# Expert routing in one piece, and the decay scan behind the third key tap: a recurrent layer on eight cores

## The chip, the cores and the metric

The kernel runs on one Trainium2 chip, on eight cores at once. No core talks to another. The time is the device time of the slowest core, in microseconds (us); the figure given for a kernel is the median of several runs. Each core has five engines that run side by side and wait for each other through semaphores: TensorE (PE; its weight loads are PEld), VectorE (DVE), ScalarE (ACT), GpSimd (POOL) and SyncE (SP, which here only issues transfers).

## The reference

```python
xn = layernorm(x)                                  # x: 4 x 512 x 256
mixed = silu(causal_conv4(xn @ W_qkv))             # 16 heads, q, k, v of 128 each
q, k = l2norm(q) * 128**-0.5, l2norm(k)
beta = sigmoid(xn @ W_b);  g = -exp(A_log) * softplus(xn @ W_a + dt_bias)
# gated delta rule, token by token, per head, state S of 128 x 128:
S = S * exp(g_t);  delta = (v_t - k_t @ S) * beta_t
S = S + outer(k_t, delta);  o_t = q_t @ S
o = rmsnorm(o * silu(xn @ W_z)) * norm_weight;  s = o @ W_out
# experts: 8 with 176 hidden columns, the two best of each token, and a shared one of 352
scores = softmax(xn @ gate_w);  top-2 weights -> comb (tokens x 8)
ffn = sum_e comb_e * ((silu(xn @ Wg_e) * (xn @ Wu_e)) @ Wd_e) + shared(xn)
out = x + s * silu(ffn)
```

## The kernel before

Each core owns 256 tokens of one sequence and looks at a window of 512, in four chunks of 128 (`NCH`). The recurrence is done chunkwise: for each head the triangular system of a chunk is formed from the products of its keys ("grams"), masked with the decay of the head, and inverted. The 32x32 blocks on the diagonals of eight heads are inverted together on VectorE (`invert`, the elimination), so each group of eight heads must have stored its masked grams before the elimination of that group can start.

The order of the work is written out by hand in steps `t`, each of six slots. `A_AT_STEP` places stage A (project, convolve, form the grams) of heads 0 to 7 in steps 0 to 7 and of heads 8 to 15 in steps 11 to 18. Within a step `a0`, `a1`, `a2` are the heads whose keys are projected for the next step, which are convolved now, and whose grams are formed now; so a head passes through three steps. Stage C (solve, state, output) of the heads runs from step 13 on, beside stage A of the later ones. Steps 8 to 10 hold the first elimination and most of the 14 tiles of the experts; three tiles (`early`) start in steps 5, 6 and 7.

What VectorE does in a step of stage A, in its program order before the change: `decay(a2)`, a running product along 512 tokens of the decay rows (L1157); the first two key taps of `a1` (L1151, 128x511 and 128x510); in slot 1 the third key tap (128x509), then `norms(a2)` and `factors(a2)` (L1164 to L1179); in slots 1 to 3 the three query taps (128x256), the masked grams (`masked`, L1185 for chunks 0 and 1, L1189 for chunks 2 and 3); in slot 4 the two value taps (128x511, 128x510), with the last masked gram between them. A tap reads its projection in PSUM, so the order of the taps also says when a bank becomes free:

```python
if j == VAL:
    pe.wait_ge(S["tap_k"], 3 * a + 3)      # values go into the bank of the keys
elif a and j == KEY:
    pe.wait_ge(S["tap_q"], 3 * a)          # keys into the bank of the last queries
```

The keys of the next head are projected in slot 5, behind the fourth gram, and that gram waits for the third masked one (`pe.wait_ge(S["bp"], NCH * a + PRE + 1)`). ScalarE applies the first tap (`tap0`, L886) and, for the values, the fourth (L892) ahead of VectorE's taps; SiLU is L911. GpSimd adds the fourth value tap (L1563) when the second value tap is done, then forms the low half of the next weights (`split`, L1487), both from and to SBUF. The decay rows of a head come by a transfer from a scratch tensor (L317) that SyncE issues a step earlier; SyncE also stores the masked grams (L334), reads back the diagonal blocks (L344) and loads the experts' weights (L310).

The routing of the tokens (`route(i)`, L1307 to L1328) is 16 tiny operations of VectorE, each waiting for the one before. `ROUTE_AT` placed them behind the second value tap of steps 0, 1 and 2: five, five and six. `COMB_STEP`, one more than the last step in that table, is the step in which TensorE turns the result round (two transposes, L790) and ScalarE copies it (L1086); SyncE stores it one step later (L404) and fetches the first rows for the experts two steps later (L330).

Of the kernel before, what the change touches and what calls it, by code (L numbers as in the profile page):

```python
# [53 lines left out]
C_AT_STEP = {}  # L54
TICK_AT = {part: {} for part in ("up", "gate", "hidden", "weigh", "down")}
ELIM_AT = {}
ROUTE_AT = {0: range(0, 5), 1: range(5, 10), 2: range(10, 16)}
COMB_STEP = max(ROUTE_AT) + 1
SLOTS = 6

# [90 lines left out]
def unit(n):  # L151
    return slice(NCH * n, NCH * n + NCH)
# [30 lines left out]
def program(nc, ctx, D):  # L183
# [108 lines left out]
    def heads_of_a(t):  # L292

        return A_AT_STEP.get(t + 1), A_AT_STEP.get(t), A_AT_STEP.get(t - 1)

    def heads_of_c(t):

        return (C_AT_STEP.get(t + 1),) + tuple(STAGE[name].get(t) for name in ("p0", "p1", "f0", "f1", "yq", "yh"))

    def live(n):  # L300
        return n is not None

    with nc.Block() as block:
# [830 lines left out]
        def _(dve):  # L1134
# [19 lines left out]
            def decay(a):  # L1154

                dve.wait_ge(S["eb"][a % 2], 16 * (a // 2) + 16)
                nc.vector.tensor_tensor_scan(out=E[:, a % 2], data0=E[:, a % 2], data1=ident4[:], initial=0.0,  # L1157
                                             op0=ALU.mult, op1=ALU.add).then_inc(S["sc"], 1)

            def norms(a):  # L1160

                r = unit(a)
                dve.wait_ge(S["sk"], a + 1)
                nc.vector.tensor_scalar(bb[:, r], ssk[:, r], EPS_L2, None, ALU.add).then_inc(S["b1"], 1)  # L1164
                nc.vector.tensor_scalar(kk[:, r], ssk[:, r], EPS_L2, None, ALU.add).then_inc(S["k1"], 1)
# [35 lines left out]
            def residual_f(n, c):  # L1201
                dve.wait_ge(S[f"ks_f{c}"], n + 1)
                if n:
                    dve.wait_ge(S[f"solve_f{c}"], n)
                i = NCH * n + PRE + c
                nc.vector.scalar_tensor_tensor(out=RF[:, c], in0=keyed(f_bank(n, c)), scalar=ncum[:, i:i + 1],
                                               in1=slot(n, V_AT + P * (PRE + c), P), op0=ALU.mult,
                                               op1=ALU.add).then_inc(S[f"r_f{c}"], 1)
# [76 lines left out]
            def slot_end(t, s):  # L1285
                if (t, s) in ELIM_AT:
                    invert(*ELIM_AT[t, s])
                m = TICK_AT["hidden"].get((t, s))
                if live(m):

                    dve.wait_ge(S["sg"], m + 1)
                    if m >= 2:
                        dve.wait_ge(S["md"], m - 1)
                    nc.vector.tensor_tensor(H[:, m % 2], B_e[m % 2][:, OWN:2 * OWN], SG[:, m % 2],  # L1294
                                            ALU.mult).then_inc(S["hp"], 1)
# [90 lines left out]
            for t in range(TAIL):  # L1386
                a0, a1, a2 = heads_of_a(t)
                up, p, p1, f, f1, yq, yh = heads_of_c(t)
                if live(a2):
                    decay(a2)  # L1390
                if live(f):
                    residual_f(f, 0)
                if live(a1):
                    conv(a1, KEY, 1)
                    conv(a1, KEY, 2)
                slot_end(t, 0)

                if live(p):
                    state_p(p, 0)
                if live(a1):  # L1400
                    conv(a1, KEY, 3)
                if live(a2):
                    norms(a2)
                    factors(a2, 0)
                slot_end(t, 1)

                if live(a1):
                    conv(a1, QRY, 1)
                if live(a2):
                    factors(a2, 1)  # L1410
                if live(p1):
                    residual_p(p1)
                if live(f):
                    state_f(f)
                if live(a1):
                    conv(a1, QRY, 2)
                if live(a2):
                    factors(a2, 2)
                    masked(a2, 0)
                    masked(a2, 1)  # L1420
                if live(yq):
                    norm(yq)
                slot_end(t, 2)

                if live(a1):
                    conv(a1, QRY, 3)
                if live(f1):
                    residual_f(f1, 1)
                if live(a2):
                    masked(a2, 2)  # L1430
                slot_end(t, 3)

                if live(a1):
                    conv(a1, VAL, 1)
                if live(p1):
                    state_p(p1, 1)
                if live(a2):
                    masked(a2, 3)
                if live(a1):
                    conv(a1, VAL, 2)  # L1440
                for i in ROUTE_AT.get(t, ()):
                    route(i)
                slot_end(t, 4)

                if live(f1):
                    gated(f1, 0)
                    gated(f1, 1)
                slot_end(t, 5)
# [159 lines left out]
```

## Time and profile before

| what | before |
|---|---|
| median of 3 runs | 382.7 us (381.35 to 385.32) |
| the profiled execution | 384.06 us; span of its slowest core (core 7) 382.3 us |
| spans of the eight cores | 370.6 to 382.3 us |
| busy share on core 7 | PE 81%, DVE 66%, ACT 53%, POOL 43% |
| mean granted TensorE clock, core 7 | 0.905 of full speed |

The profile is of one execution, on the core that took longest. An engine counts as busy only while an instruction runs; waiting is not busy. In the page's costliest groups a row reads: line, engine, operation, output and inputs, their shapes, the count, then busy time and mean ns of one, and the idle time of that engine just before, with what ended most of it. In the order of time a row reads: start in us, duration in us, engine, line, operation, and in square brackets the idle time ahead of it with its releaser. The chain of waits is followed back from the last instruction: at each step to what released it.

### The profile page before, as it was taken

To read this page: it belongs to the slowest core of one execution; us is meant where nothing else is said; L and a number is where in the kernel's file an instruction comes from. 1 tells how busy PE (TensorE), PEld (TensorE's weight loads), DVE (VectorE), ACT (ScalarE), POOL (GpSimd) and SP (SyncE) were. 2 spreads that over 40 slices of the span, in tenths; PEclk is the share of its full clock that TensorE was granted. 3 is DMA by queue.
4 is the path that set the end of the run, shared out by engine and by line. 5 is a ranking of instruction groups with operands and counts; after the bars stand their busy time and mean duration, and the time that the engine had idled before them with its cause. 6 is when DMAs were issued, how large, how long until landed. Compare 5 with 4: busy or idle time off the path is not lost.

```text
span 382.3 us, 7548 instructions; the slowest of 8 cores (370.6 to 382.3 us)
## 1 busy us (share of the span) xinstructions
PE 309.2 (81%) x2372; PEld 253.4 (66%) x2372; DVE 251.3 (66%) x757; ACT 200.8 (53%) x653; POOL 163.3 (43%) x190
## 2 busy tenths in 40 slices
PE   5655675798967478868899999978879899999994
PEld 5634563676745357755788788656768887878873
DVE  4759787998952679659787779852698332233441
ACT  2345754977650011158878878763434344645542
POOL 4505654995962143409676569663000021111232
PEclk9858986999988699989999999965789989999999
DMA  6524367556654556854756375353413221210011
GB/s 144 175 27 106 51 137 113 94 91 157 141 74 92 138 141 150 195 81 99 95 84 128 105 96 79 66 88 83 92 49 125 53 53 42 42 26 15 15 42 42
DMA packets 50727, 34.67 MB, mean 91 GB/s; under 512 B 28152, under 2 KB 45184, under 8 KB 50688
## 3 DMA queue, kind: packets, MB, share of 16 engines
q1 hardware_dynamic: 48992, 27.64, 39.0%
q0 software_dynamic: 1120, 5.51, 4.1%
q10 hardware_dynamic: 576, 1.05, 1.1%
q8 instruction: 19, 0.31, 0.3%
q14 instruction: 20, 0.16, 0.2%
HBM read 27.55 MB, written 6.63 MB: 89 GB/s over the span
## 4 chain that ended last, share of the span: by engine, by line
PE 35%; DVE 30%; DMA 11%; ACT 9%; issue 8%; SPq 5%; POOL 1%; ACTq 0%; DVEq 0%; POOLq 0%
DVE conv L1151 9%; PE bank L467 7%; DMA masked_scratch<-big 5%; DVE inv_col L1279 5%; DVE elim L1272 4%; PE bank L667 3%; ACT junk L860 2%; DVE decay L1157 2%; PE bank L507 2%; PE bank L546 2%; PE bank L552 2%; PE bank L626 2%; PE bank L577 2%; PE bank L681 2%; SPq L344 2%
## 5 line engine op out<-in xcount | busy, mean ns | idle before, releaser
L1151 DVE SCALAR_TENSOR_TENSOR conv<-bank,conv_w,conv 128x256 f32<-128x256 f32 (+3 forms) x128 | 82.0, 642 | 22.3 <-ACT tap L892 14.1
L467 PE MATMUL bank<-xh,w_lo 128*128 128x512 f32 (+1 forms) x96 | 42.1, 439 | 21.3 <-DVE conv L1151 21.3
L1555 POOL TENSOR_TENSOR rs<-rs,half 128x2 f32<-128x2 f32 x16 | 13.9, 868 | 94.3 <-DVE rs L1248 94.3
L886 ACT ACTIVATE conv<-bank,conv_w 128x512 f32<-128x512 f32 (+1 forms) x48 | 29.5, 617 | 25.5 <-PE bank L467 23.4
L467 PEld LDWEIGHTS bank<-xh,w_lo 128*128 128x128 f32 x96 | 19.7, 205 | 27.3 <-DVE conv L1151 24.4
L467 PE MATMUL bank<-xl,w_hi 128*128 128x512 f32 (+1 forms) x96 | 37.1, 387 | 0.0
L467 PE MATMUL bank<-xh,w_hi 128*128 128x512 f32 (+1 forms) x96 | 37.1, 386 | 0.0
L507 PE MATMUL bank<-big 128*128 128x128 f32 (+1 forms) x128 | 30.4, 363 | 7.1 <-DVE big L1189 4.7
L1563 POOL TENSOR_TENSOR conv<-conv,tap 128x509 f32<-128x509 f32 x16 | 25.7, 1609 | 24.3 <-DVE conv L1151 24.3
L1272 DVE TENSOR_TENSOR elim<-blocks,inv_col 128x110 f32<-128x110 f32 (+35 forms) x122 | 26.8, 259 | 13.7 <-DMA blocks<-masked_scratch 7.2
L681 PE MATMUL bank<-xnT,moe_w 128*128 128x256 f32 x112 | 29.9, 417 | 2.1 <-DMA moe_w<-in_moe_w 2.1
L1487 POOL TENSOR_TENSOR w_lo<-w_raw,w_hi 128x768 fp32r<-128x768 f32 x16 | 29.0, 1815 | 5.8 <-ACT w_hi L875 5.8
L1279 DVE TENSOR_TENSOR inv_col<-inv_col,elim 128x110 f32<-128x110 f32 (+35 forms) x122 | 28.2, 270 | 0.1
L681 PEld LDWEIGHTS bank<-xnT,moe_w 128*128 128x128 f32 x112 | 23.6, 211 | 6.5 <-DMA moe_w<-in_moe_w 2.5
L999 ACT ACTIVATE y_col<-bank 128x256 f32<-128x256 f32 x14 | 5.4, 384 | 41.2 <-PE bank L681 41.2
L1157 DVE TENSOR_TENSOR_SCAN decay<-decay,ident 128x512 f32<-128x512 f32 x16 | 23.9, 1495 | 3.4 <-DMA decay<-eg_rows_scratch 3.4
L507 PEld LDWEIGHTS bank<-big 128*128 128x128 f32 x128 | 18.5, 206 | 11.1 <-issue 6.4
L691 PE MATMUL bank<-moe_w,o_gated 128*128 128x256 f32 x56 | 16.7, 428 | 10.0 <-POOL o_gated L1503 9.0
L1503 POOL TENSOR_TENSOR o_gated<-o_gated,moe_comb 128x256 f32<-128x256 f32 x11 | 11.3, 1027 | 31.3 <-DVE o_gated L1294 16.0
L1549 POOL TENSOR_TENSOR big<-big,cum 128x256 f32<-128x256 f32 x16 | 11.7, 732 | 24.9 <-PE bank L507 24.8
L911 ACT ACTIVATE big<-conv 128x512 f32<-128x512 f32 (+1 forms) x32 | 16.7, 522 | 10.5 <-DVE conv L1151 10.4
L467 PEld LDWEIGHTS bank<-xh,w_hi 128*128 128x128 f32 x96 | 19.8, 206 | 3.5
(174 smaller groups left out, 803.6 us busy)
## 6 DMA issues: line engine op xcount, KB each, us to landing
moe_w<-in_moe_w SPq DMA_DIRECT2D x14, 384.0 KB, 5.4
w_raw<-in_W_heads POOLq DMA_DIRECT2D x14, 384.0 KB, 5.4
decay<-eg_rows_scratch SPq DMA_DIRECT2D x16, 256.0 KB, 6.6
masked_scratch<-big SPq DMA_DIRECT2D x16, 256.0 KB, 2.7
cum<-cum_rows_scratch SPq DMA_DIRECT2D x16, 128.0 KB, 8.0
w_z<-in_W_z SPq DMA_DIRECT2D x16, 128.0 KB, 2.2
w_out<-in_W_out SPq DMA_DIRECT2D x16, 128.0 KB, 2.2
inv_t_scratch<-inv_col SPq DMA_DIRECT2D x2, 512.0 KB, 3.2
```

The costliest lines, as they stand in the source:

```text
L467: last = nc.tensor.matmul(PJ[m % 2][:, 0:WIN - n0], x[:, a % NSPLIT, col:col + P], y[:, k, n0:WIN], start=(i == 0), stop=(i == len(parts) ...
L507: nc.tensor.matmul(out, slot(a, K_AT, WIN)[:, chunk(c)], rhs, start=True, stop=True).then_inc(S["gr"], 1)
L681: last = nc.tensor.matmul(B_e[m % 2][:, OWN * part:OWN * part + OWN], MW[:, m % NMOE, col:col + P], xnT[:, k, WIN - OWN:WIN], start=(k == ...
L691: last = nc.tensor.matmul(B_y[:, DM * c:DM * c + DM], H[:, m % 2, chunk(c)], MW[:, m % NMOE, 4 * P:6 * P], start=(m == 0 and c == 0), stop ...
L886: nc.scalar.activation(ACC[:, ACC_AT[j]:ACC_AT[j] + n], PJ[m % 2][:, skip:skip + n], ACT.Copy, scale=scale).then_inc(S["t0"], 1)
L911: nc.scalar.activation(out, ACC[:, ACC_AT[j]:ACC_AT[j] + n], ACT.Silu).then_inc(S["si"], 1)
L1151: nc.vector.scalar_tensor_tensor(out=acc, in0=src, scalar=w, in1=acc, op0=ALU.mult, op1=ALU.add).then_inc(S[name], 1)
L1157: nc.vector.tensor_tensor_scan(out=E[:, a % 2], data0=E[:, a % 2], data1=ident4[:], initial=0.0, op0=ALU.mult, op1=ALU.add).then_inc(S["sc ...
L1272: nc.vector.tensor_tensor(prod, bc(NB[:, j:j + 1, j + 1:BL], [P, n, m]), bc(XT[:, k:j + 1:2, j:j + 1], [P, n, m]), ALU.mult).then_inc(S["i ...
L1279: nc.vector.tensor_tensor(rows, rows, prod, ALU.subtract).then_inc(S["is"][k], 1)
L1487: nc.gpsimd.tensor_tensor(WL[:, a % NSPLIT], WR[:, a % NRAW], WH[:, a % NSPLIT].bitcast(FP32), ALU.subtract).then_inc(S["wl"], 1)
L1563: nc.gpsimd.tensor_tensor(acc, acc, TAP3[:, NTAP - 1:WIN], ALU.add).then_inc(S["cv"], 1)
```

## The change

`ROUTE_AT` now puts all 16 routing operations into step 0, and their place in a step moves from behind the second value tap to ahead of the first value tap. `COMB_STEP` follows by its formula: it was 3 and is now 1, so TensorE's transposes and ScalarE's copy move from step 3 to step 1, SyncE's store from step 4 to step 2 and the first fetch for the experts from step 5 to step 3. In every step of stage A, `decay(a2)` moves from the head of the step to behind the third key tap, ahead of `norms(a2)`. No instruction is added or removed.

```diff
-ROUTE_AT = {0: range(0, 5), 1: range(5, 10), 2: range(10, 16)}
+ROUTE_AT = {0: range(16)}
 COMB_STEP = max(ROUTE_AT) + 1
...
             for t in range(TAIL):
                 a0, a1, a2 = heads_of_a(t)
                 up, p, p1, f, f1, yq, yh = heads_of_c(t)
-                if live(a2):
-                    decay(a2)
                 if live(f):
                     residual_f(f, 0)
...
                 if live(a1):
                     conv(a1, KEY, 3)
                 if live(a2):
+                    decay(a2)
                     norms(a2)
                     factors(a2, 0)
...
                 slot_end(t, 3)
 
+                for i in ROUTE_AT.get(t, ()):
+                    route(i)
                 if live(a1):
                     conv(a1, VAL, 1)
...
                 if live(a1):
                     conv(a1, VAL, 2)
-                for i in ROUTE_AT.get(t, ()):
-                    route(i)
                 slot_end(t, 4)
```

VectorE at the end of step 0, before: the three query taps of head 0, its two value taps, the first five routing operations (`sm`, `sc`, `mx`, `eqm` are tiles of the routing), the decay scan of head 0 and the first key tap of head 1.

```order
L1151 SCALAR_TENSOR_TENSOR conv<-bank,conv_w,conv 128x256 x3
L1151 SCALAR_TENSOR_TENSOR conv<-bank,conv_w,conv 128x511
L1151 SCALAR_TENSOR_TENSOR conv<-bank,conv_w,conv 128x510
L1307 TENSOR_REDUCE sm<-lg 128x2
L1309 RECIPROCAL sm<-sm 128x2
L1311 TENSOR_TENSOR sc<-lg,sm 128x16
L1313 TENSOR_REDUCE mx<-sc 128x2
L1315 TENSOR_TENSOR eqm<-sc,mx 128x16
L1157 SCALAR_TENSOR_TENSOR decay<-decay,ident 128x512
L1151 SCALAR_TENSOR_TENSOR conv<-bank,conv_w,conv 128x511
```

The same place now, from the last of the routing operations on (the other 13 stand between the query taps and these):

```order
L1321 TENSOR_TENSOR cb<-eqm,mx 128x16
L1326 TENSOR_TENSOR cb<-cb,sel 128x16
L1328 TENSOR_TENSOR cb<-cb,sc 128x16
L1151 SCALAR_TENSOR_TENSOR conv<-bank,conv_w,conv 128x511
L1151 SCALAR_TENSOR_TENSOR conv<-bank,conv_w,conv 128x510
L1151 SCALAR_TENSOR_TENSOR conv<-bank,conv_w,conv 128x511
L1151 SCALAR_TENSOR_TENSOR conv<-bank,conv_w,conv 128x510
L1151 SCALAR_TENSOR_TENSOR conv<-bank,conv_w,conv 128x509
L1157 SCALAR_TENSOR_TENSOR decay<-decay,ident 128x512
L1164 TENSOR_SCALAR bb<-ssk 128x4
```

The value taps of head 0 are followed at once by the three key taps of head 1; the scan stands behind these, directly ahead of the norms. So it goes in each step that has both heads.

SyncE's queue in steps 2 to 5, as the difference: the store of the routing result (L404) and the first fetch of its rows (L330, from `comb_scratch`) each move two steps ahead, past the transfers that stand between.

```order
 L317 DMA decay<-eg_rows_scratch 128x512
 L321 DMA cum<-cum_rows_scratch 128x256
+L404 DMA comb_scratch<-combT 8x256
 L310 DMA moe_w<-in_moe_w 128x768
 L334 DMA masked_scratch<-big 128x4x128
 L317 DMA decay<-eg_rows_scratch 128x512
 L321 DMA cum<-cum_rows_scratch 128x256
+L330 DMA moe_comb<-comb_scratch 64x256 x2
 L310 DMA moe_w<-in_moe_w 128x768
```

The fetch now stands ahead of the read-back of the first blocks (L344) instead of behind it.

## Rows read from the trace of the kernel before

**Rows 1.** The profile page: the chain that ended last, and two groups.
```profile
PE 35%; DVE 30%; DMA 11%; ACT 9%; issue 8%; SPq 5%; POOL 1%; ACTq 0%; DVEq 0%; POOLq 0%
L999 ACT ACTIVATE y_col<-bank 128x256 f32<-128x256 f32 x14 | 5.4, 384 | 41.2 <-PE bank L681 41.2
L1503 POOL TENSOR_TENSOR o_gated<-o_gated,moe_comb 128x256 f32<-128x256 f32 x11 | 11.3, 1027 | 31.3 <-DVE o_gated L1294 16.0
```

**Rows 2.** The chain of waits in order of time: start, length, what; up to the elimination.
```profile
62.35 2.94 PE bank L467 x6
...
76.59 3.42 DMA masked_scratch<-big
...
96.87 1.40 PE bank L467 x6
...
106.65 7.30 DMA masked_scratch<-big
116.43 5.60 DMA masked_scratch<-big
```

**Rows 3.** VectorE in order of time, steps 0 to 3: taps, routing, scans.
```profile
22.65 2.96 DVE L1151 SCALAR_TENSOR_TENSOR conv<-bank,conv_w,conv 128x510 f32<-128x510 f32 x5
28.57 1.53 DVE L1151 SCALAR_TENSOR_TENSOR conv<-bank,conv_w,conv 128x511 f32<-128x511 f32 x2 [2.96 <-ACT tap L892]
30.02 0.16 DVE L1307 TENSOR_REDUCE sm<-lg 128x2 f32<-128x16 f32 x1
30.21 0.17 DVE L1309 RECIPROCAL sm<-sm 128x2 f32<-128x2 f32 x1
...
31.74 1.52 DVE L1315 TENSOR_TENSOR eqm<-sc,mx 128x16 f32<-128x16 f32 x1
33.19 1.21 DVE L1157 TENSOR_TENSOR_SCAN decay<-decay,ident 128x512 f32<-128x512 f32 x1
...
42.71 0.16 DVE L1317 TENSOR_TENSOR eqm<-eqm,rev 128x16 f32<-128x16 f32 x1
...
46.06 1.22 DVE L1157 TENSOR_TENSOR_SCAN decay<-decay,ident 128x512 f32<-128x512 f32 x1
...
55.26 0.28 DVE L1315 TENSOR_TENSOR eqm<-lg,mx 128x16 f32<-128x16 f32 x1
...
58.87 1.22 DVE L1157 TENSOR_TENSOR_SCAN decay<-decay,ident 128x512 f32<-128x512 f32 x1
```

**Rows 4.** ScalarE, GpSimd and TensorE in order of time, at single places.
```profile
29.71 0.69 ACT L886 ACTIVATE conv<-bank,conv_w 128x512 f32<-128x512 f32 x1 [0.20 <-PE bank L467]
30.20 1.27 POOL L1563 TENSOR_TENSOR conv<-conv,tap 128x509 f32<-128x509 f32 x1 [14.46 <-DVE conv L1151]
31.43 1.79 POOL L1487 TENSOR_TENSOR w_lo<-w_raw,w_hi 128x768 fp32r<-128x768 f32 x1
66.78 0.51 PE L790 MATMUL bank<-ident,cb 128*8 128x128 f32 x2
```

**Rows 5.** All engines in order of time, step 4, which has no routing.
```profile
68.39 1.49 DVE L1157 TENSOR_TENSOR_SCAN decay<-decay,ident 128x512 f32<-128x512 f32 x1
68.75 2.19 POOL L1563 TENSOR_TENSOR conv<-conv,tap 128x509 f32<-128x509 f32 x1
69.81 2.28 DVE L1151 SCALAR_TENSOR_TENSOR conv<-bank,conv_w,conv 128x511 f32<-128x511 f32 x3
72.01 0.74 DVE L1164 TENSOR_SCALAR bb<-ssk 128x4 f32<-128x4 f32 x1
77.48 0.69 ACT L886 ACTIVATE conv<-bank,conv_w 128x512 f32<-128x512 f32 x1 [0.84 <-PE bank L467]
```

**Rows 6.** VectorE in order of time: scans that wait, and a query tap.
```profile
88.40 1.22 DVE L1157 TENSOR_TENSOR_SCAN decay<-decay,ident 128x512 f32<-128x512 f32 x1 [1.61 <-DMA decay<-eg_rows_scratch]
109.41 1.41 DVE L1157 TENSOR_TENSOR_SCAN decay<-decay,ident 128x512 f32<-128x512 f32 x1 [1.79 <-DMA decay<-eg_rows_scratch]
...
211.41 0.48 DVE L1151 SCALAR_TENSOR_TENSOR conv<-bank,conv_w,conv 128x256 f32<-128x256 f32 x1 [1.10 <-ACT conv L886]
```

## The prediction, made before the changed kernel ran

> **What bounds the kernel now.** I read the page first. The chain that ended last is mixed, TensorE 35% and VectorE 30% of it [rows 1], so no share of busy time decides; each stage has to be read by itself. The chain of waits in order of time shows the first 127 us as one run of stage A: projection, taps, routing, scan, taps again, and at its end two stores of masked grams of 7.30 and 5.60 us, behind which the elimination waits [rows 2]. All that comes later waits for that elimination, so a microsecond saved before the store at 106.65 arrives at the end, unless something after it takes it back.
>
> VectorE in order of time then shows what a step is made of. The scans of heads 0 to 3 start at 33.19, 46.06, 58.87 and 68.39 [rows 3, 5]: two steps of 12.8 to 12.9 us with routing, then one of 9.5 without. In each of the three, routing stands bare between the second value tap and the scan: 30.02 to 33.19, 42.71 to 46.06, 55.26 to 58.87 [rows 3], together 10.1 us. Only a part of that is work. A routing operation takes 0.16 to 0.17 us and the next starts 0.19 later, but one that reads two SBUF operands took 1.52 us, from 31.74 to 33.26 [rows 3]; GpSimd's subtraction ran from 31.43 to 33.22 [rows 4]. It was held until that ended. And ahead of the first value tap in step 0 VectorE stands idle for 2.96 us [rows 3], with GpSimd idle too, 14.46 us long until 30.20 [rows 4].
>
> **Routing.** The query taps of step 0 end at 22.65 + 2.96 = 25.61. Sixteen operations at 0.20, unheld because GpSimd is idle there, are 3.2 us: to 28.8, against 28.57 when the value taps could start [rows 3]. So 0.25 us shows, and the value taps end at 28.8 + 1.5 = 30.3. The first tap of the next keys is done by ScalarE at 29.71 + 0.69 = 30.4 [rows 4]. The key taps of step 1 thus start at 30.4; before, they came behind routing and scan, at 33.19 + 1.21 = 34.4 [rows 3]. That is 4.0 us. Steps 1 and 2 lose their routing altogether. The result is turned round by TensorE two steps earlier; those two transposes (0.51 us [rows 4]) stand ahead of the next key projection and now lie in step 1, where I count them at 0.5. SyncE's moved store and fetch wait for what is two steps old by then: nothing.
>
> **The scan.** Moving it frees the key taps but puts it between these and the third masked gram, for which the fourth gram and, behind it, the next key projection wait. So the price is that it enters the loop from keys to keys. In step 4 that loop ran from the first key tap at 69.81 to the end of the next keys' first tap, 77.48 + 0.69 = 78.17 [rows 5]: 8.36 us, the scan outside it, and 0.58 of it a norm held by GpSimd (0.74 against the 0.16 of a tiny operation [rows 3, 5]). With the scan inside: 8.36 - 0.58 + 1.21 = 9.0 us, where the free steps of before took about 9.5. VectorE then waits some 0.9 us for the keys of the next head: this is what is late next.
>
> Whether the scan is held in its new place hangs on GpSimd. Behind the second value tap it does 1.27 + 1.79 = 3.06 us [rows 4]. In step 0 the value taps end at 30.3, so it is busy until 33.4; the third key tap of step 1 ends at 30.4 + 2.28 = 32.7. The scan is held for 0.7. In steps 2 to 4 the key taps start about 0.9 to 1.2 behind the value taps, so the third one ends 3.1 or more behind them: not held. The old place had its own collision, in which GpSimd lost: 2.19 us in step 4 for the addition that takes 1.27 alone [rows 4, 5].
>
> The Trainium skill, "SBUF — State Buffer", section "Who interferes with whom", says that a VectorE instruction with two SBUF inputs contends with a GpSimd instruction that reads SBUF, and that the loser blocks for the whole instruction. The rows agree (1.52 us, ending 0.04 behind the subtraction). By that rule alone, with the scan meeting the subtraction in every step, each step could lose up to that instruction's whole length; the last rival below is that case.
>
> **The sum up to the store.** Key taps start in step 1 at 30.4; the loop of step 1 is 9.0 + 0.7 + 0.5 = 10.2, those of steps 2 to 4 are 9.0 each: step 5 starts at 67.6. Steps 5 and 6 carry an expert tile: ScalarE 0.38 (its SiLU writes the same shape as the row of tile y_col), and from step 6 on GpSimd 1.03 ahead of its subtraction [rows 1], which holds the scan again, 0.7 by my estimate. I take 9.5 and 10.0: step 7 starts at 87.1. From key taps to the store of masked grams it was 76.59 - 69.81 = 6.78 in step 4 [rows 2, 5]; without the held norm, with the scan and its hold, 6.78 - 0.58 + 1.21 + 0.7 = 8.1. The store leaves at 95.2 instead of 106.65 [rows 2]: 11.4 us earlier.
>
> The two scans that waited for their transfer, 1.61 and 1.79 us [rows 6], are in this. The first now comes 2.3 us later in its step, which covers the wait. The second belongs to head 7, in a step without key taps, and may still wait; it is off this path, since the store of head 6 stands ahead of that of head 7 in SyncE's queue.
>
> **The later heads.** In steps 13 to 16 the scan moves into a wait: the first query tap at 211.41 came after 1.10 us of idling for ScalarE [rows 6], and the scan's 1.21 takes that and 0.1 to 0.2 more, four times. In steps 12 and 17, where VectorE has no such idle time, I count 0.2 of net loss each. Together 1.0 us lost; the ends are 3 gained, if the earlier key taps carry through, and 3 lost, if steps 12 to 18 are held for 0.5 us each.
>
> Sum: 11.4 - 1.0 = 10.4 us off the profiled execution of 384.06, so 373.7. The median of before stands 1.4 below that execution; from 382.7 the same saving gives 372.3, my forecast with rounding: **372 us**.
>
> **Rivals.**
> *Given back to the transfers.* The same bytes pass in fewer microseconds. The two masked stores already take 7.30 and 5.60 where a shorter one took 3.42 [rows 2]; if each grows by 2 us, 376. For it: the scans of heads 5 and 7 waited for a transfer [rows 6]. Against it: most steps show no such wait.
>
> *A slow TensorE.* The six matmuls of a projection took 2.94 us in step 3, where TensorE had waited for the key taps, and 1.40 in step 6 [rows 2]: about the factor of two between its levels of 1.2 and 2.4 GHz. If TensorE's wait ahead of the fourth gram, which the new order leaves in each step, brings the slow level to the key projection in all six loops, 6 x 1.54 = 9.2 us are lost again: 381.5. Against it: the waits for the key taps, which are the long ones of before, become shorter.
>
> *Routing is not hidden.* If the 16 operations keep their 10.1 us in their new place, 2.96 are covered and 7.1 show; 0.25 of those are counted: 379.
>
> *More than that.* If VectorE's wait for the next keys is shorter than 0.9 and the transfers waited for in steps 6 and 8 vanish from the path, 367.
>
> *Slower.* The scan meets GpSimd's subtraction in every step, the six loops and seven later ones. The point from which it decides: key taps that start less than 0.9 us behind the value taps, since 3.06 of GpSimd stand against 2.2 of key taps. At 0.8 us per step, 13 steps cost the 10.4 gained; at 1.2 us, between the 0.7 of step 1 and the 1.79 of a whole subtraction, they cost 15.6: 388.
>
> **How the numbers follow.** Chances: forecast 0.60, transfers 0.17, slow TensorE 0.08, more 0.08, routing not hidden 0.03, slower 0.04. The range for 8 in 10 takes in the forecast with its bounds (11.4 give or take 2, and the later heads), the transfers and the lower end of "more": 366.5 to 378.5. What a measurement of this kernel can tell from no change is about 1%, 3.8 us. Faster by more than that hold the forecast, the transfers and "more": 0.85. Within it lie the slow TensorE and the routing: 0.11. Slower: 0.04.
>
> **What would show it.** In the profile of the changed kernel: 16 routing operations of 0.16 to 0.3 us in step 0 and an idle time of almost nothing ahead of its value taps; key taps of step 1 near 30.4; starts of the key taps 9 us apart in steps 2 to 4, with VectorE's idle time of about 0.9 ahead of them, waiting for ScalarE's first tap; the addition on GpSimd back at 1.27 us; the store of head 6 near 95 us and the elimination 11 us earlier. Scans of 1.9 us or more in most steps, or steps of over 10 us, would make the prediction wrong; so would an elimination that starts early and an end that does not.

## The result, and the profile after

The changed kernel takes **372.1 us** (median of 4 runs, 371.5 to 372.81) against 382.7 for the kernel before (median of 3, 381.35 to 385.32; a fourth took 388.18); the ratio is 0.971, 95% interval 0.965 to 0.978. The forecast was 372.0. The profiled execution takes 372.65 us, 11.4 less than the 384.06 of before, on a span of 370.9 (core 7 again). In some of the runs told of below two or more cores showed a granted clock near 0.87 and took longer: the comparisons leave them out where enough others are left, single runs are given where few are, and a star marks such a time or profile.

Four groups and the chain from the page of the changed kernel. The addition's line number on GpSimd is now L1562, the subtraction's L1486.

```profile
PE 44%; DVE 28%; ACT 10%; issue 7%; DMA 7%; SPq 3%; POOL 1%; ACTq 0%; DVEq 0%; POOLq 0%
...
L1151 DVE SCALAR_TENSOR_TENSOR conv<-bank,conv_w,conv 128x256 f32<-128x256 f32 (+3 forms) x128 | 82.0, 643 | 22.6 <-ACT conv L886 16.2
L467 PE MATMUL bank<-xh,w_lo 128*128 128x512 f32 (+1 forms) x96 | 42.9, 447 | 7.1 <-DVE conv L1151 7.0
...
L1562 POOL TENSOR_TENSOR conv<-conv,tap 128x509 f32<-128x509 f32 x16 | 21.3, 1333 | 26.0 <-DVE conv L1151 26.0
...
L1157 DVE TENSOR_TENSOR_SCAN decay<-decay,ident 128x512 f32<-128x512 f32 x16 | 23.6, 1477 | 0.0
```

TensorE has a larger part of the chain, 44% where it had 35% [rows 1]. VectorE now waits for ScalarE's first tap (L886), 16.2 us in all, 7.4 of them ahead of the key taps of steps 2 to 7; that is what the prediction named as late next. The addition takes 1.33 us in the mean, near the 1.27 that it takes alone [rows 4], and on this core no scan waits for its transfer any more (0.0 in the last column).

VectorE in order of time, steps 0 to 2:

```profile
27.59 0.16 DVE L1307 TENSOR_REDUCE sm<-lg 128x2 f32<-128x16 f32 x1
...
30.69 0.18 DVE L1328 TENSOR_TENSOR cb<-cb,sc 128x16 f32<-128x16 f32 x1
30.78 3.75 DVE L1151 SCALAR_TENSOR_TENSOR conv<-bank,conv_w,conv 128x511 f32<-128x511 f32 x5
34.45 2.09 DVE L1157 TENSOR_TENSOR_SCAN decay<-decay,ident 128x512 f32<-128x512 f32 x1
...
43.64 2.32 DVE L1151 SCALAR_TENSOR_TENSOR conv<-bank,conv_w,conv 128x511 f32<-128x511 f32 x3 [2.57 <-ACT conv L886]
45.88 1.21 DVE L1157 TENSOR_TENSOR_SCAN decay<-decay,ident 128x512 f32<-128x512 f32 x1
...
52.58 2.32 DVE L1151 SCALAR_TENSOR_TENSOR conv<-bank,conv_w,conv 128x511 f32<-128x511 f32 x3 [0.96 <-ACT conv L886]
```

All routing passes in 3.28 us, one operation every 0.2 us, none held. The two value taps and the three key taps of the next head follow as one group of five without idle time. The scan of step 1 takes 2.09 us, that of step 2 its bare 1.21. But step 1, from key taps to key taps, took 43.64 - 30.78 - 1.5 = 11.4 us, and VectorE waited 2.57 at its end. TensorE at that place:

```profile
39.22 0.67 PE L507 MATMUL bank<-big 128*128 128x256 f32 x2 [2.54 <-DVE big L1189]
39.73 0.59 PE L790 MATMUL bank<-ident,cb 128*8 128x128 f32 x2
39.97 0.78 PE L467 MATMUL bank<-xh,w_lo 128*128 128x512 f32 x1
40.55 0.63 PE L467 MATMUL bank<-xl,w_hi 128*128 128x512 f32 x1
40.97 0.63 PE L467 MATMUL bank<-xh,w_hi 128*128 128x512 f32 x1
```

It waited 2.54 us for the third masked gram, and then the matmuls of the key projection started 0.43 apart, where at full clock they start 0.23 apart: its lower level of 1.2 GHz against 2.4. The granted clock by steps, column "PEclk" (from key taps to key taps, steps 1 to 4):

```profile
core 7: us, PE busy (x) PEld busy (x) DVE busy (x) ACT busy (x) POOL busy (x), PEclk, DMA share, GB/s
32.20:43.60 11.40, 8.56 (x41) 6.64 (x42) 8.60 (x19) 7.78 (x25) 9.28 (x10) 0.85 0.45 104
43.60:52.60 9.00, 6.96 (x41) 5.36 (x40) 7.73 (x19) 7.36 (x24) 5.87 (x8) 1.00 0.71 148
52.60:62.40 9.80, 7.19 (x34) 5.45 (x34) 8.02 (x18) 7.28 (x22) 7.96 (x9) 0.89 0.96 170
62.40:71.40 9.00, 7.56 (x42) 6.08 (x41) 7.71 (x18) 7.40 (x24) 6.89 (x9) 0.93 0.54 109
```

The chain of waits shows the projections of steps 1 and 3, the store of masked grams, and the key projection of step 12:

```profile
40.32 2.57 PE bank L467 x6
...
59.71 2.00 PE bank L467 x6
...
105.25 4.44 DMA masked_scratch<-big
...
167.26 2.86 PE bank L467 x6
```

The store that was waited for takes 4.44 us here, where two stores of 7.30 and 5.60 stood in the chain of before [rows 2]. So on this core the transfers became quicker. Where the elimination starts, on VectorE, first before and then after:

```profile
127.47 0.19 DVE L1272 TENSOR_TENSOR elim<-blocks,inv_col 128x31 f32<-128x31 f32 x1 [7.21 <-DMA blocks<-masked_scratch]
```

```profile
114.86 0.19 DVE L1272 TENSOR_TENSOR elim<-blocks,inv_col 128x31 f32<-128x31 f32 x1 [4.57 <-DMA blocks<-masked_scratch]
```

That is 12.6 us earlier, more than the profiled execution gains in all. Much of the last step is this core's own: as the median of the eight cores the elimination starts 11.5 us earlier (113.4 against 124.9), and from the store of head 6 to it 17.0 us pass instead of 17.6.

### The profile page after: what moved, and what is told of

It is laid out like the page before. It is cut to its first block, busy times and chain, and to the rows that moved or that the text cites. A ratio compares the mean times of both kernels' runs of the same rounds, so it can differ in the third digit from the quotient of the medians.

```text
span 370.9 us, 7548 instructions; the slowest of 8 cores (362.7 to 370.9 us)
## 1 busy us (share of the span) xinstructions
PE 306.5 (83%) x2372; PEld 252.1 (68%) x2372; DVE 238.5 (64%) x757; ACT 200.6 (54%) x653; POOL 154.9 (42%) x190
## 4 chain that ended last, share of the span: by engine, by line
PE 44%; DVE 28%; ACT 10%; issue 7%; DMA 7%; SPq 3%; POOL 1%; ACTq 0%; DVEq 0%; POOLq 0%
DVE conv L1151 9%; PE bank L467 8%; PE bank L507 4%; PE bank L667 4%; DVE inv_col L1279 4%; DVE elim L1272 4%; DVE decay L1157 4%; ACT junk L860 2%; DMA alog<-in_A_log 2%; PE bank L577 2%; PE bank L552 2%; PE bank L546 2%; PE bank L626 2%; ACT conv L886 2%; PE bank L627 2%
## 5 line engine op out<-in xcount | busy, mean ns | idle before, releaser
L1151 DVE SCALAR_TENSOR_TENSOR conv<-bank,conv_w,conv 128x256 f32<-128x256 f32 (+3 forms) x128 | 82.0, 643 | 22.6 <-ACT conv L886 16.2
L1554 POOL TENSOR_TENSOR rs<-rs,half 128x2 f32<-128x2 f32 x16 | 11.1, 696 | 92.4 <-DVE rs L1248 92.4
L467 PE MATMUL bank<-xh,w_lo 128*128 128x512 f32 (+1 forms) x96 | 42.9, 447 | 7.1 <-DVE conv L1151 7.0
L886 ACT ACTIVATE conv<-bank,conv_w 128x512 f32<-128x512 f32 (+1 forms) x48 | 29.5, 615 | 24.9 <-PE bank L467 23.2
L507 PE MATMUL bank<-big 128*128 128x128 f32 (+1 forms) x128 | 29.6, 356 | 14.4 <-DVE big L1189 12.3
L1272 DVE TENSOR_TENSOR elim<-blocks,inv_col 128x110 f32<-128x110 f32 (+35 forms) x122 | 26.6, 256 | 10.6 <-issue 5.9
L1486 POOL TENSOR_TENSOR w_lo<-w_raw,w_hi 128x768 fp32r<-128x768 f32 x16 | 29.1, 1818 | 8.0 <-ACT w_hi L875 8.0
L1562 POOL TENSOR_TENSOR conv<-conv,tap 128x509 f32<-128x509 f32 x16 | 21.3, 1333 | 26.0 <-DVE conv L1151 26.0
L681 PE MATMUL bank<-xnT,moe_w 128*128 128x256 f32 x112 | 27.5, 392 | 0.0
L691 PE MATMUL bank<-moe_w,o_gated 128*128 128x256 f32 x56 | 15.8, 410 | 11.2 <-POOL o_gated L1502 10.3
L1534 POOL TENSOR_TENSOR kk<-kk,half 128x4 f32<-128x4 f32 x16 | 16.5, 1030 | 20.1 <-DVE kk L1165 19.9
L681 PEld LDWEIGHTS bank<-xnT,moe_w 128*128 128x128 f32 x112 | 22.0, 198 | 3.8 <-DMA moe_w<-in_moe_w 0.5
L467 PEld LDWEIGHTS bank<-xl,w_hi 128*128 128x128 f32 x96 | 20.4, 212 | 2.2
L1548 POOL TENSOR_TENSOR big<-big,cum 128x256 f32<-128x256 f32 x16 | 11.7, 732 | 23.5 <-PE bank L507 23.5
```

The source lines that it names most:

```text
L467: last = nc.tensor.matmul(PJ[m % 2][:, 0:WIN - n0], x[:, a % NSPLIT, col:col + P], y[:, k, n0:WIN], start=(i == 0), stop=(i == len(parts) ...
L507: nc.tensor.matmul(out, slot(a, K_AT, WIN)[:, chunk(c)], rhs, start=True, stop=True).then_inc(S["gr"], 1)
L681: last = nc.tensor.matmul(B_e[m % 2][:, OWN * part:OWN * part + OWN], MW[:, m % NMOE, col:col + P], xnT[:, k, WIN - OWN:WIN], start=(k == ...
L691: last = nc.tensor.matmul(B_y[:, DM * c:DM * c + DM], H[:, m % 2, chunk(c)], MW[:, m % NMOE, 4 * P:6 * P], start=(m == 0 and c == 0), stop ...
L886: nc.scalar.activation(ACC[:, ACC_AT[j]:ACC_AT[j] + n], PJ[m % 2][:, skip:skip + n], ACT.Copy, scale=scale).then_inc(S["t0"], 1)
L1151: nc.vector.scalar_tensor_tensor(out=acc, in0=src, scalar=w, in1=acc, op0=ALU.mult, op1=ALU.add).then_inc(S[name], 1)
```

## The experiments

Two things were open: whether the scan's move is worth anything, and what the slow key projections cost. A step is measured here from one store of masked grams to the next (SyncE, L334), as the median over the eight cores of the profiled execution; heads 0 to 4 stand for steps 1 to 4, heads 8 to 9 for step 12.

| kernel | 0 to 1 | 1 to 2 | 2 to 3 | 3 to 4 | 8 to 9 |
|---|---|---|---|---|---|
| before | 13.07 | 13.29 | 8.76 | 9.95 | 11.43 |
| the change | 9.28 | 9.28 | 9.59 | 9.27 | 12.92 |
| the change again | 9.28 | 9.28 | 10.10 | 9.28 | 12.92 |
| routing only | 9.07 | 9.07 | 9.07 | 9.24 | 11.43 |
| routing only, again | 9.07 | 9.07 | 9.07 | 9.23 | 11.43 |
| scan only * | 11.97 | 12.51 | 9.02 | 9.28 | 12.94 |
| routing, scan moved for heads 0 to 7 * | 9.28 | 9.28 | 9.86 | 9.28 | 11.44 |
| routing, scan moved for heads 8 to 15 | 9.07 | 9.07 | 9.07 | 9.23 | 12.92 |
| the change, TensorE kept busy | 9.51 | 9.29 | 9.29 | 9.28 | 11.42 |
| the change, scan in halves * | 9.14 | 9.12 | 9.13 | 9.23 | 11.96 |
| routing only, query tap first, again | 8.76 | 8.81 | 8.81 | 9.15 | 11.56 |

**Each part alone.** Theory A was the prediction's own account, theory B that the parts need each other. Routing only:

```diff
+                if live(a2):
+                    decay(a2)
                 if live(f):
                     residual_f(f, 0)
...
                 if live(a2):
-                    decay(a2)
                     norms(a2)
```

> The change's routing, with the scan back at the head of its step. Theory A (the prediction): the saving is the bare routing, and the scan's move is about neutral. Without it the value taps of step 0 end near 30.3, the scan runs behind them, the key taps of step 1 start near 32.5 and the free steps take 8.8 to 9.5 us, as step 4 of before did, so the store of head 6 leaves about as early as with the whole change; 373 to 375 us, a ratio of 0.972 to 0.978. The transfer waits ahead of the scans in steps 6 and 8 stay. Rival B: the scan's move carries at least a third of the saving, because it frees the key taps and covers those waits: 377 or more, a ratio of 0.982 or above.

Measured: 366.82, 367.69 and 370.42 us, against 381.05 for the kernel before on that chip. Both theories missed: the routing alone is quicker than the whole change was on its chip. Its steps 1 to 3 are 9.07 us long, on every core within 0.03. One such step on core 7, VectorE, GpSimd and TensorE, and the busy times of the stretch:

```profile
56.79 1.81 DVE L1157 TENSOR_TENSOR_SCAN decay<-decay,ident 128x512 f32<-128x512 f32 x1
58.53 2.29 DVE L1151 SCALAR_TENSOR_TENSOR conv<-bank,conv_w,conv 128x511 f32<-128x511 f32 x3
60.73 0.74 DVE L1164 TENSOR_SCALAR bb<-ssk 128x4 f32<-128x4 f32 x1
```

```profile
56.48 1.04 POOL L1495 TENSOR_TENSOR big<-big,kk 128x512 f32<-128x512 f32 x1
57.48 2.18 POOL L1563 TENSOR_TENSOR conv<-conv,tap 128x509 f32<-128x509 f32 x1
59.62 1.82 POOL L1487 TENSOR_TENSOR w_lo<-w_raw,w_hi 128x768 fp32r<-128x768 f32 x1
```

```profile
55.02 0.67 PE L507 MATMUL bank<-big 128*128 128x256 f32 x2 [1.14 <-DVE big L1189]
```

```profile
52.00:61.00 9.00, 6.60 (x37) 5.11 (x37) 8.81 (x19) 7.31 (x23) 8.25 (x9) 1.00 1.03 180
```

At the head of the step the scan is held 0.6 us (1.81 against 1.21), and the norm behind the key taps another 0.58. VectorE is busy 8.81 of 9.00 us: the step is the sum of its work and these two holds. Even so it is shorter than the change's 9.28, and TensorE waits only 1.14 us ahead of the fourth gram, at a granted clock of 1.00.

The scan's move as in the change, with the old `ROUTE_AT` and its old place:

> The scan moved, the routing left as before in steps 0, 1 and 2. Theory A: in the three steps with routing the next keys are ready while VectorE still routes, so the scan's move costs nothing there and saves TensorE's long wait; in the others it lengthens the loop from keys to keys to 9.0. About 2 us saved in each routed step less 0 to 0.5 lost in the others, 1 to 3 lost in the later heads: 379 to 382, a ratio of 0.987 to 0.996. Rival B: a third of the saving or more comes from the scan: 379 or less.

Measured: 380.08 and 382.19* us, beside 381.05. A's numbers hold, but so would no change at all. Routing steps become 11.97 and 12.51 us instead of 13.07 and 13.29, and step 12 becomes 12.94 instead of 11.43.

**Where the move costs.** Routing in one piece, the scan moved for heads 0 to 7 alone:

```diff
-                    decay(a2)
+                    if t <= ELIM_DONE[0]:
+                        decay(a2)
                     norms(a2)
```

and at the head of the step for the others.

> The change, but with the scan moved only for heads 0 to 7; heads 8 to 15 have it at the head of the step, as before. The trace of the change puts the price of the move for the later heads at 3 us (its lead over before falls from 13.1 us at the key taps of step 11 to 10.0 at those of step 14), where the prediction had 1.0. If the move itself does that, step 12 takes 9.2 us again and the time is 369 to 370. Rival: the loss in step 12 is the slow clock of TensorE that comes by other gaps as well: 371 to 373, no difference from the change.

Measured: 369.76 and 375.04* us; the first lies where it was expected. The steps say more than the time: 9.28 where the scan is moved, and 11.44 for step 12, where it is not. From key taps to key taps step 12 takes 9.2 again, as expected (9.18 to 9.22 on five cores, 9.6 on three).

Sixteen routing operations in step 0, but behind the value taps:

```diff
                     conv(a1, VAL, 2)
+                for i in ROUTE_AT.get(t, ()):
+                    route(i)
```

> All 16 routing operations in step 0, but behind its second value tap, where before had the first five; the scan as in the change. Theory A (hidden in the wait for the value taps): here nothing covers them, and GpSimd's addition and subtraction, 3.06 us, hold the operations with two operands in SBUF: 3.5 to 5 us bare, ahead of the key taps of step 1: 375 to 377, a ratio of 0.978 to 0.984. Rival: the gain comes from gathering them in one step, wherever in it they stand: 372 to 373.

Measured: 372.27 and 375.83 us. VectorE on core 3:

```profile
29.43 1.09 DVE L1311 TENSOR_TENSOR sc<-lg,sm 128x16 f32<-128x16 f32 x1
...
30.76 1.53 DVE L1315 TENSOR_TENSOR eqm<-sc,mx 128x16 f32<-128x16 f32 x1
...
34.40 0.18 DVE L1328 TENSOR_TENSOR cb<-cb,sc 128x16 f32<-128x16 f32 x1
34.49 2.31 DVE L1151 SCALAR_TENSOR_TENSOR conv<-bank,conv_w,conv 128x511 f32<-128x511 f32 x3
```

Two operations are held there, and all of the 5.5 us from 29.04 to 34.49 stand ahead of the key taps. The first store of masked grams leaves at 42.4 us (median of the cores) instead of 38.6 in the change. So the place ahead of the value taps is worth about 4 us at the start of stage A. The two times do not decide how much of that arrives at the end: one lies in the rival's range, the other in theory A's.

**The whole change beside the routing alone, on one chip.**

> The change once more, beside the three others on the same chip. Theory C (the moved scan leaves TensorE waiting ahead of the fourth gram, its granted clock falls in some steps and the key projection behind it takes twice as long; the scan itself costs what it cost at the head of the step): 371 to 373 us, as in the first runs, and 3 to 5 us above the kernel with the routing alone. Rival D (the scan between the key taps and the norms costs time by itself, in each step, at any clock): the same time. Rival N (the two kernels do not differ, the first runs compared two chips): within 1.5 us of the routing alone.

Measured: 371.98 us (371.21 to 374.19, ratio to before 0.976, 0.972 to 0.980).

> Routing in one piece, scan at the head of the step, once more, beside the whole change on the same chip. C and D: 366.5 to 369 us, 3 to 5 us below the whole change. N: within 1.5 us of it.

Measured: 369.09 us (367.07 to 371.1, ratio 0.967, 0.963 to 0.971). The routing alone is 2.9 us quicker, so rival N falls.

**TensorE kept busy.** The change, and ahead of the fourth gram in steps 1 to 4 and 12:

```diff
+                if t in (1, 2, 3, 4, 12):
+                    for _ in range(10):
+                        nc.tensor.matmul(B_f[:, 0:P], ident, ident, start=True, stop=True)
                 if live(a2):
                     grams(a2, (3,))
```

> The change with ten added 128x128 matmuls ahead of the fourth gram in steps 1 to 4 and 12, whose results nobody reads: TensorE works where it would wait. C: no step of heads 0 to 7 with a clock below 0.97 from step 1 on, step 1 below 10.5 us instead of 11.4 and step 3 near 9.0 instead of 9.9 on core 7, 368 to 370 us in all. D: clock as high, but 371 to 373 us, since the loop keeps the scan. A third outcome, that the added matmuls delay the gram and lengthen steps 1 to 4 by 0.5 us each: 373 to 375.

Measured: 369.88 us (369.0 to 370.74, ratio 0.970, 0.966 to 0.974), 2.1 below the change on the same chip, and none of its six runs as long as any of the change's. Core 0 in step 12, the gram and the first two key matmuls: the change again, then TensorE kept busy, then the routing alone.

```profile
164.86 0.67 PE L507 MATMUL bank<-big 128*128 128x256 f32 x2 [1.92 <-DVE big L1189]
...
166.29 0.79 PE L467 MATMUL bank<-xh,w_lo 128*128 128x512 f32 x1
166.88 0.63 PE L467 MATMUL bank<-xl,w_hi 128*128 128x512 f32 x1
```

```profile
162.72 2.40 PE L784 MATMUL bank<-ident 128*128 128x128 f32 x20
164.95 0.60 PE L507 MATMUL bank<-big 128*128 128x256 f32 x2
...
166.09 0.50 PE L467 MATMUL bank<-xh,w_lo 128*128 128x512 f32 x1
166.42 0.40 PE L467 MATMUL bank<-xl,w_hi 128*128 128x512 f32 x1
```

```profile
161.44 0.67 PE L507 MATMUL bank<-big 128*128 128x256 f32 x2 [0.61 <-DVE big L1189]
162.65 0.50 PE L467 MATMUL bank<-xh,w_lo 128*128 128x512 f32 x1
162.98 0.39 PE L467 MATMUL bank<-xl,w_hi 128*128 128x512 f32 x1
```

With the scan behind the third key tap the gram waits 1.92 us and the key projection runs at the lower level; with work in the wait, or with the scan at the head, it runs at the upper one. With TensorE kept busy step 12 takes 11.42 us on every core, where the median of the change is 12.92, and step 3 takes 9.29 instead of 10.10. The clock and the time came as theory C said, its 9.0 for step 3 did not: the loop with the scan in it stays 0.2 longer than with the scan outside. Why the first interval is 9.51 here is not shown.

Two readings weaken C all the same. From store to store the table hides part of step 12, as the scan already delays the store of head 8: from key taps to key taps step 12 takes 9.2 us on all 16 cores with the scan at the head, 10.2 to 10.3 on the four cores of the change that kept the clock, 11.3 to 12.2 on its other twelve, and 10.6 on all eight with TensorE kept busy (the added matmuls cost some of that: the third masked gram was done at 164.42, the gram began at 164.95). And the mean span of the eight cores, over the same runs, is 366.8 us for the change, 365.8 with TensorE kept busy and 363.0 with the routing alone. So the fill gives back most of what the slowest core loses, but only 1.0 of the 3.8 us that a core loses in the mean; the rest is still lost with the clock of these steps kept up, as theory D would have it.

**The scan moved for heads 8 to 15 alone**, the same edit with the condition turned round.

> Routing in one piece; the scan at the head of the step for heads 0 to 7 and behind the third key tap for heads 8 to 15. C: the loss of the scan's move lies mostly in the first group (2.3 us of its 4 by the marks of the first runs), so this is 1 to 2 us better than the whole change is against the routing alone: the store of head 6 as early as with the routing alone, the stretch between the eliminations as long as in the whole change (104.0 us against 105.0), 366 to 368 us. D: each of the 13 steps loses alike, so the second group's seven steps cost half of the loss: 369 to 370.

Measured: 372.29 us (five runs from 370.85 to 372.58; two more took 368.97 and 375.81; ratio 0.975, 0.971 to 0.979). Both expectations missed. The steps are as C says, 9.07 in the first group and 12.92 in step 12, but the time is that of the whole change, and its interval lies above that of the routing alone (0.963 to 0.971). So the loss does not lie mostly in the first group: moving the scan for the second group alone costs the slowest core as much as moving it for both. In the mean span of the cores it costs 2.8 of the 3.8 us (365.8 against 363.0). Why the two groups do not add up stays open.

**The scan in halves.** 256 tokens at the head of the step (`decay(a2, 0)`), 256 behind the third key tap (`decay(a2, 1)`):

```diff
-            def decay(a):
+            def decay(a, i):
...
+                r = slice(OWN * i, OWN * i + OWN)
...
-                nc.vector.tensor_tensor_scan(out=E[:, a % 2], data0=E[:, a % 2], data1=ident4[:], initial=0.0,
+                nc.vector.tensor_tensor_scan(out=E[:, a % 2, r], data0=E[:, a % 2, r], data1=ident4[:, r], initial=0.0,
```

Beside it ran the routing alone, and the kernel of the next paragraph.

> Routing in one piece, scan at the head of the step: the measure for the two kernels beside it. 367.5 to 369.5 us; steps of heads 1 to 3, from one store of masked grams to the next, 9.07 us each, step 12 at 11.43.

> The change with the scan cut in two instructions of 256 tokens: the first at the head of the step, where the whole change leaves VectorE waiting for the next keys, the second behind the third key tap. Theory C (what the moved scan costs is 0.2 us in each free step and a slow TensorE in some): steps of 8.7 to 9.1 us, since half of the scan lies in the wait and half in the loop; step 12 below 12.9; 367 to 370 us. Rival: the two pieces meet GpSimd's instructions in both places and are held in each: steps of 9.3 us and more, 372 us or above.

Measured: the routing alone 376.61 us (ratio 0.984, 0.970 to 0.998), the halves 377.36 (0.979, 0.965 to 0.993), on a chip where the kernel before took 388.5; both times missed what was expected, and they tell nothing apart. The steps do. On core 5 of the halves:

```profile
56.24 1.27 DVE L1158 TENSOR_TENSOR_SCAN decay<-decay,ident 128x256 f32<-128x256 f32 x1
...
59.64 1.27 DVE L1158 TENSOR_TENSOR_SCAN decay<-decay,ident 128x256 f32<-128x256 f32 x1
...
77.92 1.52 DVE L1158 TENSOR_TENSOR_SCAN decay<-decay,ident 128x256 f32<-128x256 f32 x1 [2.92 <-DMA decay<-eg_rows_scratch]
...
81.57 0.68 DVE L1158 TENSOR_TENSOR_SCAN decay<-decay,ident 128x256 f32<-128x256 f32 x1
```

A half takes 0.68 us alone and 1.27 in both places where GpSimd is at work, so each is held 0.6, and the step is 9.13 us: the rival's holds, at about C's length. In step 6 the half at the head waits 2.92 us for its transfer.

**The first query tap ahead of the norms**, routing in one piece, scan at the head:

```diff
+                if live(a1):
+                    conv(a1, QRY, 1)
                 if live(a2):
                     norms(a2)
                     factors(a2, 0)
                 slot_end(t, 1)

-                if live(a1):
-                    conv(a1, QRY, 1)
```

> Routing in one piece, scan at the head, and the first query tap put ahead of the norms, which in each step are held about 0.58 us by GpSimd's subtraction. If VectorE's work alone sets the step of 9.07 us (it has no idle time in steps 1 to 4), the tap's 0.45 us fills the hold: steps of 8.6 us, the store of head 6 some 2.5 us earlier, 365.5 to 367.5 us. Rival: GpSimd (about 8.3 us busy of 9.07, holds included) or the loop through the key projection sets the step as well: 9.0 us, the same time as the kernel beside it, within 1 us.

Measured, on that same chip: 375.07 us (ratio 0.981, 0.968 to 0.993), which tells it from nothing. So once more:

> The first query tap ahead of the norms, routing in one piece, scan at the head, once more, since cores of three dies' halves ran at a granted clock of 0.87 in the first measurement. Its free steps were 8.8 us against 9.07 there; five steps make 1.3 us, so 367.5 to 368 us, a ratio to the kernel before of 0.960 to 0.965, against 0.967 with the norms first. Rival: what is gained in the steps is lost ahead of the elimination, whose blocks come by a transfer: 0.966 to 0.969.

Measured: 369.46 us (five runs, 368.07 to 370.69; a sixth took 376.59; ratio 0.970, 0.966 to 0.975). Missed, and the rival's time is nearer, though not at the place that it named. VectorE on core 5:

```profile
67.59 0.34 DVE L1164 TENSOR_SCALAR bb<-ssk 128x4 f32<-128x4 f32 x1
...
75.12 2.44 DVE L1157 TENSOR_TENSOR_SCAN decay<-decay,ident 128x512 f32<-128x512 f32 x1 [2.24 <-DMA decay<-eg_rows_scratch]
```

The norm is held 0.2 instead of 0.58 and the free steps are 8.8 us, but the scan of step 6 then waits for its decay rows, 0.8 to 3.0 us on seven of the eight cores. The quicker steps run into the transfer. No kernel run here is measurably better than the routing alone.

## Why the prediction was right, and where its steps were not

The time came out as forecast, but two terms missed in opposite directions, and one choice in the working was wrong.

**Routing: right.** 3.2 us were forecast, 3.28 measured, unheld, with almost nothing showing. The query taps ended 2.07 us later than in the execution before (27.68 against 25.61), ahead of anything that the change touches; without that the key taps of step 1 start at 32.3 - 2.07 = 30.2, forecast 30.4.

**Step 1: mis-sized.** 10.2 forecast, 11.4 on core 7; on the five cores that kept the clock 9.7 to 10.0. The hold by GpSimd was right (2.09 - 1.21 = 0.88 against 0.7). What was missing on core 7 is the lower clock: six matmuls 0.2 us further apart are 1.2 us. Step 3 lost 0.9 in the same way. This is the rival of a slow TensorE, which had a chance of 0.08 as the whole story and no term in the sum. It came in part: in the change's two profiled executions the clock was low for most of the projection in 15 of the 64 key projections of steps 1 to 4 (8 cores each). With the scan at the head it was low in none of 64, with TensorE kept busy in none of 32. The argument against that rival was that TensorE's waits become shorter. Against the routing steps of before they do. There the value projections of steps 1 to 3, behind waits for the key taps of 4.3 to 4.5 us (medians), ran at 0.39 to 0.46 us from matmul to matmul on all eight cores; in the change they run at 0.25 to 0.26 on all eight. So a part of what the routing gives is TensorE's clock, which the working holds only in that its loop of 9.0 is taken from step 4, where that projection ran at 0.25. But the waits do not become shorter than in the same kernel with the scan at the head: 1.4 to 2.5 us ahead of the fourth gram instead of 1.1. The Trainium skill, "TensorE: Matmul & The Clock Gate", section "What's actually happening", says that the array runs at 1.2 GHz by default and that activity lifts it to 2.4; the spacings of 0.43 and 0.23 us agree. Which of the waits brings the clock down, and which does not, stays open: in step 1 of the change the clock fell behind a wait of 2.54 us on core 7 and did not behind one of 2.54 on core 6.

**The free loop of 9.0: nearly right; its comparison wrong.** At full clock the steps are 9.28 us from store to store, 8.94 to 9.25 on core 7 from key taps to key taps (steps 2, 4 and 5). But the gain of the scan's move was read against "about 9.5" for the free steps of before, from 58.87 to 68.39 [rows 3, 5]. That step holds the projection of 2.94 us [rows 2], at the lower clock. With the routing alone a free step is 9.07. So the scan's move, which the prediction took for a gain of 0.5 per step, is a loss of 0.2 and now and then a slow projection. The term that hid this is the wait of 0.9 us for the next keys. It was forecast well (0.96 and 0.98 in steps 3 and 5), but a wait on VectorE is time that the scan could have filled at the head of the step.

**Steps 5 and 6:** 9.5 and 10.0 forecast; 9.25 and 10.09 measured.

The terms behind step 1 are read below on core 7, the slowest of both profiles, and beside it as means over the eight cores, in us:

| stretch | before | the change | the change again | TensorE kept busy | routing only | routing only, again |
|---|---|---|---|---|---|---|
| first key taps to the store of head 6 | 84.7 | 73.8 | 74.1 | 73.2 | 72.3 | 71.9 |
| to the first elimination | 18.1 | 17.2 | 17.5 | 17.3 | 16.4 | 17.0 |
| key taps of step 11 to those of step 14 | 29.9 | 31.7 | 31.9 | 30.6 | 30.0 | 30.1 |
| span | 376.6 | 366.2 | 368.0 | 366.4 | 361.6 | 362.1 |

**The store of head 6: nearly right, but not on core 7.** Forecast 11.4 us earlier; measured 8.25 there (98.40 against 106.65), 10.3 without the late start. Over the eight cores the stretch up to it became 10.6 to 10.9 us shorter.

**Transfers: the wrong sign.** No term was given for a gain, and the rival lets each masked store grow by 2 us. On core 7 the lead grows from 8.25 to 12.6 between the store of head 6 and the elimination: 4.35 us given, since the stores took 4.44 where they took 7.30 and 5.60. Over the eight cores it is 0.6 to 0.9, so most of the 4.35 is one core in one execution. Of the scans' waits for decay rows, 1.61 and 1.79 [rows 6], the first is gone on all 16 cores, as the later place of the scan promised; the second, of head 7, stays on five of them (0.4 to 2.6 us). With the scan at the head the first stays too: on 5 of 16 cores with the routing alone, on seven of eight when the steps get shorter still.

**The later heads: mis-sized.** Forecast a loss of 1.0, bounds 3 either way. On core 7 the lead falls from 13.1 us at the key taps of step 11 to 10.9 at those of step 13 and 10.0 at those of step 14, and stays there to the second elimination. Over the eight cores 1.8 to 2.0 us go in the same steps, most of it in step 12. The waits that the prediction saw from step 13 on did take in the scan: from store to store these steps have the same length with the scan in either place, 12.81, 13.46 and 12.70 us, and only step 16 is 0.3 longer (12.0 instead of 11.7). The 0.2 allowed for step 12 was too little: the scan is held there (1.97 us), which costs 1.0 from key taps to key taps even on the four cores that kept the clock, and on the others the clock falls behind the gram's wait. From store to store step 12 took 12.9 us or more on 12 of 16 cores of the change, 11.4 on the other four, on all 16 with the scan at the head and on all eight with TensorE kept busy.

**The sum:** on core 7, 8.25 + 4.35 - 3.1, with 0.5 more up to the key taps of step 11 and 1.4 behind the second elimination, make the 11.4 measured on the profiled execution, where 10.4 were forecast. That the median was met to 0.1 us owes something to errors that cancelled. Of the signs listed for the changed profile, the routing, the wait of 0.9 and the addition came as told; the spacing of steps 1 and 3 did not, and the store near 95 came on the eight cores (95.9 as their median) but not on core 7.

**The mechanism, as the experiments leave it.** All of the gain comes from the routing: once in one piece, ahead of the value taps, it costs what VectorE idled there anyway, and the value projections of steps 1 to 3 keep the upper clock. The scan's move takes 2.9 us of that gain back (371.98 against 369.09 on one chip). That a part of this loss is TensorE's clock is shown: keeping TensorE busy returns 2.1 of the 2.9 on the slowest core. That it is most of the loss is not: in the mean span it returns 1.0 of 3.8, and in the table above it gives back 0.6 to 0.9 of 1.9 us up to the store of head 6 and about 1.2 of 1.8 in steps 11 to 13. The rest goes with the longer loop and with step 12, and in part with the added matmuls themselves; how it divides is open.

## What to carry to other kernels

Split a change into its parts before crediting it: here one part gave more than the whole, and the other took some back. Read each term on all cores before believing it: 4.35 us of quicker transfers on one core were 0.6 to 0.9 over eight. Before reading a step's length as the price of an order of work, look at the granted clock of that stretch, since a step with one slow projection is no measure of a free one. An operation moved off the head of a loop and into a dependency chain may lengthen a wait on another engine, and what that wait does to TensorE's clock can cost more than the operation itself: in step 12 the move cost 1.0 us where the clock held and 2.1 to 3.0 where it fell.

## What the runs showed of the hardware

A collision between VectorE and GpSimd goes both ways within one step: with the scan at the head GpSimd's instruction holds the scan by 0.6 us, and the scan then holds the addition, 2.18 us instead of 1.27. The Trainium skill, "SBUF — State Buffer", section "Who interferes with whom", says that issue order decides who blocks, and these rows agree. One pair did not collide, in step 1 of the change, on GpSimd and on VectorE:

```profile
36.76 1.03 POOL L1534 TENSOR_TENSOR kk<-kk,half 128x4 f32<-128x4 f32 x1 [0.46 <-DVE kk L1165]
```

```profile
37.10 0.15 DVE L1175 TENSOR_TENSOR bb<-bb,beta 128x4 f32<-128x4 f32 x1
```

VectorE's operation has two SBUF inputs and ran its plain 0.15 us inside an instruction of GpSimd that reads SBUF as well. By the rule of that section of the Trainium skill, that a VectorE instruction with two SBUF inputs contends with a GpSimd instruction that reads SBUF, it would have waited; here the measurement decides, with the reserve that spans on GpSimd are rough.
